# A selective-scan tower on one core: two of a slot's 48 state products go from GpSimd to VectorE

## The chip, the cores and the metric

The kernel runs on one core of one Trainium2 chip. The metric is the device time of one execution in microseconds; the median of three executions is 12189.17 us (12187.38 to 12189.84). In the text DVE is VectorE, POOL is GpSimd, ACT is ScalarE, PE is TensorE (PEld its weight loads) and SP is the engine that issues most of the transfers.

## The reference, cut to what matters

An embedding, two Mamba blocks, a third Mamba-like block, a mixture of three attention experts, a windowed attention with 12 heads and an MLP follow each other, all on 128 sequences of 128 tokens with 192 channels. The change touches the selective scan alone, which all three Mamba blocks contain (384 inner channels, 16 states):

```python
deltaA = jnp.exp(delta[..., None] * A)
dBu = delta[..., None] * Bm[:, :, None, :] * u[..., None]
...
_, h = jax.lax.associative_scan(comb, (deltaA, dBu), axis=1)
y = jnp.einsum('bldn,bln->bld', h, Cm)
return y + u * D
```

For every channel and state, a recurrence runs over the tokens; the result h is multiplied by C ("weighed") and summed over the 16 states.

## The kernel before, in words

Sequences are taken in groups of four (512 columns), and two groups share a round, so there are 16 rounds. A round has 6 slots: slot k (0 to 5) is one Mamba block of one of the two groups. A slot has 48 beats, one for each pair of state n (0 to 15) and channel block m (0 to 2, 128 channels each); beat x is state x // 3, block x % 3. Each beat has these steps on 128x512 tiles:

- POOL makes the input of the scan, `state <- w * bw` (L726), three beats ahead.
- ACT makes the decay, `exp(delta * A)`, into one of two PSUM banks dA (L869), two beats ahead. It has to wait until the bank's last user, two beats before, is done (`wait_decays_bank`).
- DVE runs the scan (L1096). For block 0 the result goes into the dA bank, and DVE weighs it at once, `state <- dA * cw` (L1106). For blocks 1 and 2 it stays in the state tile, and POOL weighs it, `state <- state * cw` (L734), two beats later.
- PE adds the weighed state into y_sum by a product with the identity (L434), three beats later. POOL's L726 of 12 beats later, which overwrites the tile, waits for that.

The `cw` and `bw` rows are broadcast from DRAM by SP, three rows in rotation; SP's `load_outputs` waits for the weighing of the row before the one that it overwrites. Every engine's stream is written out in program order, with semaphores between the engines. Between the beats stands other work: the preparation of the next slot (norm, input projection, convolution, softplus; `before`, with the norm's statistics on DVE around beats 8 and 9, its small POOL steps at beats 10 (`NORM_VAR`) and 12 (`NORM_STEP`), and four DVE products L1172 to L1175 at beats 30, 33 and 39), the closing of the slot before (`post`), and the tail of an earlier group (`experts`, `heads`, `mlp`), whose attention units take three beats each and whose DVE steps (L1188, L1196 to L1201, L1209, L1110, L1230) stand behind the scan of their beat. The first round has no tail. In a beat DVE's order is scan, weighing, `post`, `before`, tail; POOL's is L726, L734, `before`, tail.

The last rounds repeat the earlier ones almost to the instruction: slot starts of one round are found again about 741 us later. The rows below are from the round that starts at 7406.2 us, whose slots begin at 7406.2, 7536.2, 7651.2, 7777.2, 7909.8 and 8027.2 us, unless another is named.

## Time and profile before

| | |
|---|---|
| device time, median of three | 12189.17 us |
| profiled execution, its own device time | 12176.7 us |
| its span, first to last instruction | 12174.9 us |
| PE busy | 10120.2 us, 83% |
| POOL busy | 9878.7 us, 81% |
| DVE busy | 9171.8 us, 75% |
| ACT busy | 7224.2 us, 59% |
| granted TensorE clock, mean | 0.917 |

A row of the groups gives an engine's busy time in one line of the code, its mean in ns, then the idle time of the engine just before these instructions and what ended most of it. Many idle microseconds before an instruction say that it came late, not that it holds up anyone; for that one has to see who waits for it.

### The profile page before, as it was taken

How to read it: one execution, taken by the hardware profiler on the slowest of the kernel's cores; microseconds unless marked ns; L12 is line 12 of the kernel's file. 1: busy time of each engine (PE TensorE's matmuls, PEld its weight loads, DVE VectorE, ACT ScalarE, POOL GpSimd, SP SyncE). 2: the span in 40 equal slices, each digit the busy share in tenths (PEclk: the TensorE clock that was granted, in tenths of full speed). 3: DMA queues.
4: the chain of work that ended last, by engine and by line, in shares of the span. 5: the costliest groups of instructions: out<-in, count | busy, mean ns of one | idle time of the engine just before them, and what ended most of it. 6: DMA issues, size and time to landing. Idle time of an engine off the chain costs nothing. (4 is left out here: it accounts for less than half of the span.)

```text
span 12174.9 us, 153265 instructions
## 1 busy us (share of the span) xinstructions
PE 10120.2 (83%) x33042; PEld 5283.5 (43%) x33042; DVE 9171.8 (75%) x12055; ACT 7224.2 (59%) x12941; POOL 9878.7 (81%) x9216
## 2 busy tenths in 40 slices
PE   5788888888888888888888888888888888888887
PEld 2244444443444444444444444434444444444446
DVE  6777877777777777777878777777777777778771
ACT  4556565655666566666565666656665666665653
POOL 6988888878888888887888888788888888878870
PEclk8899999999999999999999999999999999999996
DMA  3222222222222222222222222222222222222220
GB/s 80 80 73 70 75 71 71 72 69 74 70 73 72 70 71 73 72 74 66 75 70 73 73 70 73 68 74 71 72 72 70 72 73 72 74 66 75 69 68 3
DMA packets 493046, 855.55 MB, mean 70 GB/s; under 512 B 71002, under 2 KB 92224, under 8 KB 492000
## 3 DMA queue, kind: packets, MB, share of 16 engines
q1 hardware_dynamic: 485472, 830.98, 23.0%
q0 software_dynamic: 6528, 13.38, 0.7%
q8 instruction: 320, 5.24, 0.2%
q14 instruction: 726, 5.95, 0.2%
HBM read 825.20 MB, written 18.94 MB: 69 GB/s over the span
## 5 line engine op out<-in xcount | busy, mean ns | idle before, releaser
L726 POOL TENSOR_TENSOR state<-w,bw 128x512 f32<-128x512 f32 x4611 | 5796.8, 1271 | 142.9 <-PE y_sum L434 107.9
L434 PE MATMUL y_sum<-state,ident 128*128 128x512 f32 x9216 | 5000.2, 650 | 427.5 <-POOL state L734 278.5
L734 POOL TENSOR_TENSOR state<-state,cw 128x512 f32<-128x512 f32 x3072 | 3907.7, 1272 | 1340.0 <-DVE state L1096 1338.6
L869 ACT ACTIVATE dA<-delta,decay 128x512 f32<-128x512 f32 x4610 | 3171.5, 690 | 2722.7 <-DVE state L1096 1591.5
L1096 DVE TENSOR_TENSOR_SCAN state<-dA,state 128x512 f32<-128x512 f32 x3072 | 3658.5, 1211 | 587.7 <-ACT dA L869 557.8
L434 PEld LDWEIGHTS y_sum<-state,ident 128*128 128x128 f32 x9216 | 1682.3, 205 | 1933.3 <-issue 1155.2
L1096 DVE TENSOR_TENSOR_SCAN dA<-dA,state 128x512 f32<-128x512 f32 x1536 | 1866.1, 1215 | 238.0 <-ACT dA L869 204.1
L409 PE MATMUL side<-xT,in_w 96*128 96x512 f32 x2328 | 1216.3, 648 | 224.3 <-DVE u L1161 138.2
L1106 DVE TENSOR_TENSOR state<-dA,cw 128x512 f32<-128x512 f32 x1536 | 1063.0, 692 | 160.7 <-DVE dA L1096 0.5
L1188 DVE TENSOR_REDUCE least<-side 128x4 f32<-128x512 f32 x480 | 329.8, 687 | 842.5 <-PE side L562 787.7
L1161 DVE SCALAR_TENSOR_TENSOR u<-side,conv_w,u 128x508 f32<-128x508 f32 (+2 forms) x873 | 647.5, 742 | 376.5 <-ACT u L933 355.9
L409 PEld LDWEIGHTS side<-xT,in_w 96*128 96x128 f32 x2328 | 458.1, 205 | 917.0 <-issue 607.0
L504 PEld LDWEIGHTS outputs<-vv,probsT 128*128 128x128 f32 x3840 | 540.8, 209 | 309.0 <-issue 197.5
L562 PE MATMUL side<-qk 32*128 32x128 f32 x3072 | 460.4, 291 | 140.2 <-ACT probs L983 55.6
L983 ACT ACTIVATE probs<-side,least 128x128 f32<-128x128 f32 x1920 | 543.0, 367 | 51.0 <-DVE least L1188 50.8
L562 PEld LDWEIGHTS side<-qk 32*128 32x128 f32 x3072 | 388.3, 194 | 403.9 <-issue 329.1
L504 PE MATMUL outputs<-vv,probsT 128*128 128x17 f32 (+1 forms) x3840 | 537.7, 276 | 25.7 <-ACT probsT L851 22.7
L403 PE MATMUL side<-ident,mixed 128*96 128x128 f32 x1280 | 234.9, 316 | 350.8 <-ACT mixed L907 330.7
L445 PEld LDWEIGHTS side<-out_w,gate 128*128 128x128 f32 x2304 | 379.7, 190 | 137.2 <-issue 103.2
L445 PE MATMUL side<-out_w,gate 128*128 128x192 f32 x2304 | 411.6, 329 | 26.4 <-ACT probs L983 17.2
L489 PEld LDWEIGHTS side<-ident,probs 128*128 128x128 f32 x1920 | 259.5, 158 | 384.3 <-issue 227.1
L464 PE MATMUL side<-u,x_w 128*44 128x512 f32 x582 | 298.5, 653 | 144.9 <-ACT u L944 144.9
(160 smaller groups left out, 10908.6 us busy)
## 6 DMA issues: line engine op xcount, KB each, us to landing
bw<-bc_dram SPq DMA_DIRECT2D x1539, 256.0 KB, 3.2
cw<-bc_dram SPq DMA_DIRECT2D x1537, 256.0 KB, 3.2
out_dram<-ht SPq DMA_DIRECT2D x32, 384.0 KB, 2.8
bc_dram<-x_dbl SPq DMA_DIRECT2D x97, 64.0 KB, 1.6
fetched<-in_emb_dram,rows_now POOLq DMA_INDIRECT x136, 3.5
in_w<-in_in_w_dram SPq DMA_DIRECT2D x1, 1152.0 KB
in_w<-in_in_w_dram SPq DMA_DIRECT2D x1, 576.0 KB
out_w<-in_out_w_dram SPq DMA_DIRECT2D x1, 576.0 KB
```

The lines of the kernel that those rows point to most:

```text
L409: ins = pe.matmul(tile[0:m, :], weight(k), src[0:KC, k, :], start=k == 0, stop=k == CH - 1)
L434: pe.matmul(y_sum[m][:, :], ident[:, :], state[n % HRS][:, m, :], start=False, stop=n == NS - 1, skip_group_check=True).then_inc(summed, 1)
L445: ins = pe.matmul(tile[:, (b % 2) * C:(b % 2 + 1) * C], gate[s][:, m, b * T:(b + 1) * T], out_w[:, l, m, :], start=m == 0, stop=m == MB - 1)
L504: ins = pe.matmul(outputs[:, at * width:(at + 1) * width], probsT[(t0 + a) % 2][:, b, :], vv[:, b, a * width:(a + 1) * width], start=True, ...
L562: ins = pe.matmul(tile[:, at], qk[rows_, g, at], qk[rows_, HGS + g, at], start=True, stop=True)
L726: pool.tensor_tensor(state[n % HRS][:, m, :], w[s][:, m, :], bw[row % ROWS][:, :], ALU.mult).then_inc(in_ready, 1)
L734: pool.tensor_tensor(state[n % HRS][:, m, :], state[n % HRS][:, m, :], cw[row % ROWS][:, :], ALU.mult).then_inc(weighed, 1)
L869: act.activation(decays_bank(k, ("scan", x))[:, :], delta[s][:, m, :], ACT.Exp, scale=decay[:, l, m, n:n + 1]).then_inc(exp_ready, 1)
L983: ins = act.activation(probs[(t0 + a) % 2][:, b, :], tile[:, b * P:(b + 1) * P], ACT.Exp, bias=least[:, (t0 + a) % UNITS, b:b + 1], scale= ...
L1096: dve.tensor_tensor_scan(out=tile[:, :] if m < DW else to, data0=tile[:, :], data1=to, initial=0.0, op0=ALU.mult, op1=ALU.add).then_inc(sc ...
L1106: dve.tensor_tensor(state[n % HRS][:, m, :], tile[:, :], cw[row % ROWS][:, :], ALU.mult).then_inc(first_weighed, 1)
L1161: ins = dve.scalar_tensor_tensor(out=acc[:, :, lag:T], in0=x[:, :, 0:T - lag], scalar=conv_w[:, l, m, 3 - lag:4 - lag], in1=acc[:, :, lag: ...
```

## The change

Of the 48 products of a slot, DVE weighed 16 (block 0) and POOL 32. Now DVE also weighs block 1 of states 3 and 11, which are beats 10 and 34, so that DVE has 18 and POOL 30. The scans of these two beats write into the dA bank instead of the state tile, ACT's decays of beats 12 and 36 wait for DVE's product instead of the scan, and the waits of PE, SP and ACT count by the new shares. Over 96 slots 192 products change engines.

```diff
@@ -112,8 +112,18 @@
     GATHER = 16 * SEQS
     HRS, ROWS = 4, 3
 
-    DW = 1
-    PW = MB - DW
+
+    BLOCK1 = (3, 11)
+    BY_DVE = tuple(x % MB == 0 or (x % MB == 1 and x // MB in BLOCK1) for x in range(BEATS))
+    DVE_BEFORE = tuple(sum(BY_DVE[:x]) for x in range(BEATS + 1))
+    DVE_WEIGHS, POOL_WEIGHS = DVE_BEFORE[BEATS], BEATS - DVE_BEFORE[BEATS]
+
+    def weighed_by_dve(k, x):
+        return k * DVE_WEIGHS + DVE_BEFORE[x]
+
+    def weighed_by_pool(k, x):
+        return k * POOL_WEIGHS + x - DVE_BEFORE[x]
+
     SIDE, DECAYS = 2, 2
     TAIL_UNITS = E + H
 
@@ -425,10 +435,10 @@
                     return
                 _, s, l = group_of(k)
                 n, m = divmod(x, MB)
-                if m < DW:
-                    pe.wait_ge(first_weighed, upto(i, SLOTS * NS * DW, (k * NS + n) * DW + m + 1))
+                if BY_DVE[x]:
+                    pe.wait_ge(first_weighed, upto(i, SLOTS * DVE_WEIGHS, weighed_by_dve(k, x + 1)))
                 else:
-                    pe.wait_ge(weighed, upto(i, SLOTS * NS * PW, (k * NS + n) * PW + m - DW + 1))
+                    pe.wait_ge(weighed, upto(i, SLOTS * POOL_WEIGHS, weighed_by_pool(k, x + 1)))
                 if x == first_sum[m]:
                     pe.wait_ge(seeded, upto(i, SLOTS * MB, k * MB + m + 1))
                 pe.matmul(y_sum[m][:, :], ident[:, :], state[n % HRS][:, m, :], start=False, stop=n == NS - 1,
@@ -648,9 +658,10 @@
             def load_outputs(k, n):
                 _, s, _ = group_of(k)
                 row = k * NS + n
-                sp.wait_ge(first_weighed, upto(i, SLOTS * NS * DW, (row + 1 - ROWS) * DW))
+                k_, n_ = divmod(row + 1 - ROWS, NS)
+                sp.wait_ge(first_weighed, upto(i, SLOTS * DVE_WEIGHS, weighed_by_dve(k_, n_ * MB)))
                 sp.sem_inc(gate_sp, 1)
-                sp.wait_ge(weighed, upto(i, SLOTS * NS * PW, (row + 1 - ROWS) * PW))
+                sp.wait_ge(weighed, upto(i, SLOTS * POOL_WEIGHS, weighed_by_pool(k_, n_ * MB)))
                 sp.sem_inc(gate_sp, 1)
                 sp.dma_start(cw[row % ROWS][:, :], scratch[s:s + 1, 1, n, :].broadcast_to([P, N])).then_inc(cw_loaded[row % ROWS], 16)
 
@@ -728,7 +739,7 @@
             def weigh(k, x):
                 n, m = divmod(x, MB)
                 row = k * NS + n
-                if m == DW:
+                if BY_DVE[x - 1]:
                     pool.wait_ge(cw_loaded[row % ROWS], upto(i, 16 * SLOTS * NS // ROWS, 16 * (row // ROWS + 1)))
                 pool.wait_ge(scanned, upto(i, SLOTS * BEATS, k * BEATS + x + 1))
                 pool.tensor_tensor(state[n % HRS][:, m, :], state[n % HRS][:, m, :], cw[row % ROWS][:, :], ALU.mult
@@ -787,7 +798,7 @@
                         if part != "last" and k_ >= 0:
                             make_input(k_, x)
                         k_, x = behind(k, beat, 2)
-                        if x % MB >= DW and (scanned_before(part, k) if k_ < k else k >= 0) and (k_ < 0 or scans(part)):
+                        if not BY_DVE[x] and (scanned_before(part, k) if k_ < k else k >= 0) and (k_ < 0 or scans(part)):
                             weigh(k_, x)
                         if part != "last":
                             before(k, beat)
@@ -855,8 +866,8 @@
                 n, m = divmod(x, MB)
                 if kind == "soft":
                     act.wait_ge(delta_set, upto(i, SLOTS * MB, (k + 1) * MB + x + 1))
-                elif m < DW:
-                    act.wait_ge(first_weighed, upto(i, SLOTS * NS * DW, (k * NS + n) * DW + m + 1))
+                elif BY_DVE[x]:
+                    act.wait_ge(first_weighed, upto(i, SLOTS * DVE_WEIGHS, weighed_by_dve(k, x + 1)))
                 else:
                     act.wait_ge(scanned, upto(i, SLOTS * BEATS, k * BEATS + x + 1))
 
@@ -1093,7 +1104,7 @@
                 dve.wait_ge(in_ready, upto(i, SLOTS * BEATS, k * BEATS + beat + 1))
                 dve.wait_ge(exp_ready, upto(i, SLOTS * BEATS, k * BEATS + beat + 1))
                 tile = decays_bank(k, ("scan", beat))
-                dve.tensor_tensor_scan(out=tile[:, :] if m < DW else to, data0=tile[:, :], data1=to, initial=0.0,
+                dve.tensor_tensor_scan(out=tile[:, :] if BY_DVE[beat] else to, data0=tile[:, :], data1=to, initial=0.0,
                                        op0=ALU.mult, op1=ALU.add).then_inc(scanned, 1)
 
             def weigh(k, n, m):
@@ -1292,7 +1303,7 @@
                     for beat in range(BEATS):
                         if k >= 0 and scans(part):
                             scan(k, beat)
-                            if beat % MB < DW:
+                            if BY_DVE[beat]:
                                 weigh(k, *divmod(beat, MB))
                         if posts(part, k):
                             post(k, beat)
```

On DVE in slot 4, the program stands as follows around beat 34 before. SCALAR_TENSOR_TENSOR at L1096 is the scan of a beat, and REGISTER_ALU rows only set up a wait.

```order
L1174 TENSOR_TENSOR dA1<-dA1,delta1 128x512
L1078 REGISTER_ALU
L1175 TENSOR_TENSOR w1<-dA1,u 128x512
L1093 REGISTER_ALU
L1096 SCALAR_TENSOR_TENSOR state3<-dA0,state3 128x512
L1083 REGISTER_ALU
L1110 TENSOR_TENSOR ht1<-ht1,side1 128x384
L1093 REGISTER_ALU
L1096 SCALAR_TENSOR_TENSOR state3<-dA1,state3 128x512
```

And so of the change at the same place (its line numbers are 11 higher):

```order
L1185 TENSOR_TENSOR dA1<-dA1,delta1 128x512
L1089 REGISTER_ALU
L1186 TENSOR_TENSOR w1<-dA1,u 128x512
L1104 REGISTER_ALU
L1107 SCALAR_TENSOR_TENSOR dA0<-dA0,state3 128x512
L1117 TENSOR_TENSOR state3<-dA0,cw0 128x512
L1094 REGISTER_ALU
L1121 TENSOR_TENSOR ht1<-ht1,side1 128x384
L1104 REGISTER_ALU
L1107 SCALAR_TENSOR_TENSOR state3<-dA1,state3 128x512
```

One product more stands between the scan of beat 34 and the tail's addition of `side1` into `ht1`. On POOL in slot 5 the stretch from the input of beat 14 to the norm's step of the next slot reads before:

```order
L726 TENSOR_TENSOR state0<-w1,bw0 128x512
L725 REGISTER_ALU
L726 TENSOR_TENSOR state1<-w1,bw1 128x512
L733 REGISTER_ALU
L734 TENSOR_TENSOR state3<-state3,cw2 128x512
L746 TENSOR_TENSOR step<-var,root 128x4
L702 REGISTER_ALU
L747 TENSOR_TENSOR step<-step,root 128x4
```

And of the change:

```order
L737 TENSOR_TENSOR state0<-w1,bw0 128x512
L736 REGISTER_ALU
L737 TENSOR_TENSOR state1<-w1,bw1 128x512
L757 TENSOR_TENSOR step<-var,root 128x4
L713 REGISTER_ALU
L758 TENSOR_TENSOR step<-step,root 128x4
```

POOL's product of beat 10 no longer stands ahead of the norm's step; the same holds at beat 12 of every slot, and the product of beat 34 is gone from beat 36.

## Rows read from the trace of the kernel before

**Rows 1.** The page: busy time of each engine, share of the span, instructions.
```profile
PE 10120.2 (83%) x33042; PEld 5283.5 (43%) x33042; DVE 9171.8 (75%) x12055; ACT 7224.2 (59%) x12941; POOL 9878.7 (81%) x9216
```

**Rows 2.** Groups of the page: busy, mean ns | idle before, releaser.
```profile
L726 POOL TENSOR_TENSOR state<-w,bw 128x512 f32<-128x512 f32 x4611 | 5796.8, 1271 | 142.9 <-PE y_sum L434 107.9
L434 PE MATMUL y_sum<-state,ident 128*128 128x512 f32 x9216 | 5000.2, 650 | 427.5 <-POOL state L734 278.5
L734 POOL TENSOR_TENSOR state<-state,cw 128x512 f32<-128x512 f32 x3072 | 3907.7, 1272 | 1340.0 <-DVE state L1096 1338.6
...
L1096 DVE TENSOR_TENSOR_SCAN state<-dA,state 128x512 f32<-128x512 f32 x3072 | 3658.5, 1211 | 587.7 <-ACT dA L869 557.8
...
L1096 DVE TENSOR_TENSOR_SCAN dA<-dA,state 128x512 f32<-128x512 f32 x1536 | 1866.1, 1215 | 238.0 <-ACT dA L869 204.1
...
L1106 DVE TENSOR_TENSOR state<-dA,cw 128x512 f32<-128x512 f32 x1536 | 1063.0, 692 | 160.7 <-DVE dA L1096 0.5
```

**Rows 3.** Timeline of DVE, slot 5, beats 34 to 37: start us, us, instruction.
```profile
8120.71 2.33 DVE L1096 TENSOR_TENSOR_SCAN state<-dA,state 128x512 f32<-128x512 f32 x2
8122.96 1.21 DVE L1096 TENSOR_TENSOR_SCAN dA<-dA,state 128x512 f32<-128x512 f32 x1
8124.27 0.69 DVE L1106 TENSOR_TENSOR state<-dA,cw 128x512 f32<-128x512 f32 x1
8124.87 0.68 DVE L1188 TENSOR_REDUCE least<-side 128x4 f32<-128x512 f32 x1
```

**Rows 4.** Timeline of DVE, slot 1, beats 10 and 11.
```profile
7559.58 2.34 DVE L1096 TENSOR_TENSOR_SCAN state<-dA,state 128x512 f32<-128x512 f32 x2
```

**Rows 5.** Timeline of DVE, slot 2, beat 34.
```profile
7749.81 0.16 DVE L1196 RECIPROCAL rden<-outputs 128x4 f32<-128x4 f32 x1
```

**Rows 6.** Timeline of DVE, slot 4, beat 10.
```profile
7930.07 1.23 DVE L1096 TENSOR_TENSOR_SCAN state<-dA,state 128x512 f32<-128x512 f32 x1
7931.21 0.53 DVE L1110 TENSOR_TENSOR ht<-ht,side 128x384 f32<-128x384 f32 x1
```

**Rows 7.** Timeline of all engines, slot 4, beats 34 to 36; [idle before <-releaser].
```profile
8003.30 0.53 DVE L1110 TENSOR_TENSOR ht<-ht,side 128x384 f32<-128x384 f32 x1
...
8003.97 1.96 PE L409 MATMUL side<-xT,in_w 96*128 96x512 f32 x4 [1.30 <-DVE ht L1110]
...
8007.13 2.48 POOL L726 TENSOR_TENSOR state<-w,bw 128x512 f32<-128x512 f32 x2
8007.24 1.23 DVE L1096 TENSOR_TENSOR_SCAN dA<-dA,state 128x512 f32<-128x512 f32 x1 [1.78 <-ACT dA L869]
...
8008.58 0.69 DVE L1106 TENSOR_TENSOR state<-dA,cw 128x512 f32<-128x512 f32 x1
```

**Rows 8.** Timeline of DVE, slot 0, the tail's step behind beat 36.
```profile
7512.29 0.69 DVE L1188 TENSOR_REDUCE least<-side 128x4 f32<-128x512 f32 x1 [0.33 <-PE side L562]
```

**Rows 9.** Timeline of DVE, slot 2, the tail's step behind beat 11.
```profile
7677.18 0.17 DVE L1230 TENSOR_REDUCE small<-side 128x4 f32<-128x12 f32 x1 [0.85 <-PE side L518]
```

**Rows 10.** Timeline of POOL, slot 4 beat 42 to slot 5 beat 12.
```profile
8017.44 1.26 POOL L734 TENSOR_TENSOR state<-state,cw 128x512 f32<-128x512 f32 x1 [0.79 <-DVE state L1096]
...
8052.59 2.49 POOL L726 TENSOR_TENSOR state<-w,bw 128x512 f32<-128x512 f32 x2
8055.04 1.26 POOL L734 TENSOR_TENSOR state<-state,cw 128x512 f32<-128x512 f32 x1
```

**Rows 11.** Timeline of ACT, slot 5, beats 13 to 15.
```profile
8055.47 0.69 ACT L869 ACTIVATE dA<-delta,decay 128x512 f32<-128x512 f32 x1 [1.42 <-DVE state L1096]
8057.45 1.49 ACT L905 ACTIVATE w<-fetched,rstd 128x192 f32<-128x192 f32 x4 [1.29 <-POOL rstd L750]
```

**Rows 12.** Windows of the first round and two later ones: us, busy (x), PEclk, DMA.
```profile
99.60:748.70 649.10, 472.88 (x1084) 191.13 (x1085) 524.40 (x626) 356.54 (x580) 603.45 (x537) 0.88 0.27 80
...
6669.00:7406.20 737.20, 623.58 (x2062) 325.99 (x2062) 572.15 (x750) 449.40 (x806) 616.56 (x575) 0.93 0.25 72
7406.20:8147.20 741.00, 623.52 (x2062) 325.40 (x2062) 571.70 (x750) 449.13 (x806) 616.94 (x575) 0.93 0.25 72
```

## The prediction

> **What bounds the kernel now.** I read the page's busy line first. PE, POOL and DVE stand at 83, 81 and 75% [rows 1], so the shares name no bound, and the change looks like a relief: it takes products from the busier engine. The second view is the groups, read for who waits for whom. DVE's 4608 scans have 825.7 us of idle time ahead of them, and 761.9 us of it was ended by ACT's decays; the rows name no wait for POOL's inputs. POOL, on the other hand, is idle 1340.0 us before its weighing products, and 1338.6 us of that was ended by DVE's scan. PE waited 278.5 us for POOL's products, over 9216 matmul records, and POOL 107.9 us for PE [rows 2]. So POOL mostly follows DVE; it is late for someone only in places.
>
> The third view is the timeline around the twelve places of a round, beats 10 and 34 of six slots, followed from each instruction to whatever ended last before it: the instruction ahead on its engine, or the one that released its wait. Followed this way through a whole later round of 741 us, time goes mainly to DVE and PE in turn, then ACT; POOL has about 40 us of it, in one stretch.
>
> **What a product more costs DVE.** Where DVE does a scan, a product and the next instruction without a pause, 8124.87 - 8122.96 = 1.91 us pass from the scan's start to that instruction. Between the starts of two scans in a pair it is 2.33 - 1.21 = 1.12 us [rows 3]. The product thus costs 0.79 us; I take 0.78. That the scan now writes PSUM adds 1215 - 1211 = 4 ns [rows 2], nothing. The other end for this price is zero, where DVE has an idle gap right behind.
>
> Five of the twelve places have no such gap:
> - slot 5, beat 34: two scans, a third, a product and L1188 back to back [rows 3], in a run that goes on to the end of the slot;
> - slot 1, beat 10: scans 10 and 11 back to back [rows 4], in a run that ends only in the convolution, for which PE waits;
> - slot 2, beat 34: L1196 comes directly behind the scan [rows 5], in a run of over ten DVE instructions;
> - slot 4, beat 10: L1110 directly behind the scan [rows 6], then statistics and scan 12, whose bank ACT needs;
> - slot 4, beat 34: L1110 directly behind the scan. PE, idle for 1.30 us, waits for it; PE's L409 is awaited by ACT, and ACT's next decay by DVE, which stands idle for 1.78 us [rows 7].
>
> That is 5 x 0.78 = 3.90 us a round. At slot 0, beat 34, the unit's L1188 behind beat 36 waits 0.33 us for PE's scores [rows 8]; with the 0.08 us by which unpaused instructions overlap, 0.41 us are covered and 0.37 us come through. At slot 2, beat 10, the gate's L1230 waits 0.85 us for PE [rows 9]: covered, barely. The other five (slots 0, 3 and 5 at beat 10, slots 1 and 3 at beat 34) have more room than 0.78 us before DVE's next meeting with another engine; I take nothing. What is queued behind DVE's product everywhere are the next scan, ACT's decay of two beats later (it now waits for the product instead of the scan) and the tail's DVE step. Sum of costs: 4.27 us a round.
>
> **What a product less gives.** POOL's products in a row stand 2.49 - 1.26 = 1.23 us apart [rows 10]. From 8017.44 us on, POOL runs without a pause over the slot boundary to the product of beat 10 at 8055.04 us; behind that stand its norm steps, and ACT waits 1.29 us for the last of them [rows 10, 11]. So in slot 5 at beat 10 the product lies on the path. Its removal cannot give 1.23 us: ACT's instruction before, a decay that itself waited for DVE's scan [rows 11], comes 0.78 us later now, so 1.29 - 0.78 = 0.51 us are won, by the unpaused overlap 0.55. At the other eleven places of a round POOL waits for DVE a few products later, or nobody waits for it; nothing is won. SP's loads of cw wait for both engines' products of a row and have one condition in each relieved and delayed; they do not appear among the costly waits.
>
> **The first round** has no tail and is another case: POOL is busy 603.45 of 649.10 us, 93%, DVE 524.40 [rows 12]. There twelve products less are worth up to 12 x 1.23 = 14.8 us, less where POOL waits for just the scan that DVE's product delays. I take 12, between 0 and 14.8.
>
> **The sum.** 4.27 - 0.55 = 3.72 us in each of 15 rounds is 56 us; minus 12 for the first leaves +44 us. From the profiled execution's own 12176.7 us that gives 12220.7. The three timed runs have a median 12.5 us above it, so for the measured time I predict 12189.2 + 44 = **12233 us**, 0.36% slower. A measurement of this kernel tells about 0.2%, 24 us, from no change.
>
> A warning of the Trainium skill (Perfetto Trace Analysis, Optimizing Scalar/DVE Operations; SBUF — State Buffer, SBUF: two separate sides) speaks against moving work between these two: they share a port pair, and an instruction that holds it blocks the other. By such a lock each DVE product could hold POOL for 0.69 us. The trace shows none for this form: POOL's pair at 8007.13 takes 2.48 us, with DVE's scan and then its product at 8008.58 beside it [rows 7], against 2.49 alone [rows 10]. The page's own condition, two SBUF inputs, is not met either, since this product reads one of its two from PSUM.
>
> **Rivals.**
> - *GpSimd is the bound after all.* For it: 81% busy, PE's 278.5 us, the stretch in slot 5. If every removed product came off the path: 192 x 1.23 = 236 us, 11953 us. Against: POOL's 1338.6 us of waiting for DVE [rows 2]. It decides faster from the point where more than four of a round's twelve products lie on the path (4 x 1.23 = 4.9 us against 4.27). Chance 0.07; also for its partial forms, 12000 to 12164.
> - *TensorE's clock falls differently.* The same 2062 matmul records took 737.20 us in one round and 741.00 in the next [rows 12], which is as large as my effect per round. The granted clock changes between 1.2 and 2.4 GHz after pauses and busy stretches, and the change shifts both. If the tail rounds, most of which take about 741 us, all fell to the short form, about 11 x 3.6 = 40 us would be given back: 12193 us, no change. Chance 0.18, and 0.05 that it goes beyond this to faster. It can equally add 15 us or more, which the range has. The Trainium skill (TensorE: Matmul & The Clock Gate, What's actually happening) holds the low clock for the default that activity lifts; the two rounds agree with a clock that hangs on when PE pauses, and by this rule alone nobody can say which way.
> - *All twelve places are exposed,* since small gaps are used up by other delays: 12 x 0.78 = 9.4 us a round, 140 in all, minus 12: 12317 us. For it: slot 2's gap exceeds the price by 0.07 us alone [rows 9]. Chance 0.12.
> - *Everything is covered.* DVE is idle for a quarter of the span [rows 1]; then only the first round's 12 us show: 12177 us. Against: five places without a gap. Chance 0.05.
> - My forecast, 12205 to 12265: 0.53.
>
> **How the numbers follow.** Faster by over 0.2% are the first rival and the clock's further 0.05: 0.12. Within 0.2% are the clock and the covered case: 0.23. Slower are my forecast and the exposed places: 0.65. The third rival's partial forms fill what lies between 12265 and 12317, about half of it up to 12300. A range of 12180 to 12300 therefore leaves out 0.12 below and 0.06 above.
>
> **What would show it.** In the profile after: DVE's busy time up by about 192 x 0.69 = 133 us, POOL's down by 192 x 1.27 = 244 us, with POOL's idle time growing by more than it sheds; slots 1, 2, 4 and 5 longer by 0.8, 0.8, 1.6 and 0.2 us, slot 3 as it was, the first round shorter by some 12 us. I am wrong if the tail rounds do not become longer while PE's clock is as before; if they differ by more than 4 us from 744.5 us with other low-clock stretches, the clock decided it.

## The result: 0.74% slower

| | before | changed |
|---|---|---|
| device time, median | 12187.62 us (6 runs) | 12278.23 us (6 runs) |
| changed / before, with 95% interval | | 1.0074, 1.0061 to 1.0086 |
| span of the profiled execution | 12174.9 us | 12277.9 us |
| its mean granted TensorE clock | 0.917 | 0.902 |

The changed kernel takes 91 us more. The forecast was 44 us more, the range reached to 12300, and the likeliest case ended at 12265. So the measured time lies in the range, but in the part between 12265 and 12300 that the prediction gave to partial forms of another case.

The page's busy line and the row of the granted clock (tenths, 40 slices of the span):

```profile
PE 10284.9 (84%) x33042; PEld 5368.0 (44%) x33042; DVE 9258.8 (75%) x12247; ACT 7222.5 (59%) x12941; POOL 9651.7 (79%) x9024
...
PEclk8899999999999999999999999998999999999996
```

The groups that answer to [rows 2]:

```profile
L737 POOL TENSOR_TENSOR state<-w,bw 128x512 f32<-128x512 f32 x4611 | 5799.7, 1271 | 247.1 <-PE y_sum L444 212.4
L444 PE MATMUL y_sum<-state,ident 128*128 128x512 f32 x9216 | 5070.4, 658 | 373.2 <-POOL state L745 250.2
L745 POOL TENSOR_TENSOR state<-state,cw 128x512 f32<-128x512 f32 x2880 | 3653.4, 1269 | 1520.0 <-DVE state L1107 1517.5
...
L1107 DVE TENSOR_TENSOR_SCAN state<-dA,state 128x512 f32<-128x512 f32 x2880 | 3432.6, 1211 | 552.5 <-ACT dA L880 541.0
...
L1117 DVE TENSOR_TENSOR state<-dA,cw 128x512 f32<-128x512 f32 x1728 | 1195.5, 692 | 167.3 <-DVE dA L1107 0.5
```

Against [rows 1] DVE has 192 instructions and 87.0 us more, POOL 192 instructions and 227.0 us less. POOL did not use its relief: its idle time ahead of the weighing products grew from 1340.0 to 1520.0 us, that ahead of the inputs from 142.9 to 247.1. And one number moves that the change does not touch: PE has the same 33042 records and is busy 164.7 us longer. A matmul of `y_sum` reads the same operands and takes 658 ns instead of 650. PE did nothing more, it ran more of its work at the lower of its two clocks.

### Where in a round the time came

Windows by slot for one later round. Before first, slots 0 to 5 (us, busy of each engine, PEclk):

```profile
7406.20:7536.20 130.00, 109.55 (x385) 60.29 (x386) 94.38 (x119) 77.38 (x149) 105.45 (x100) 0.89 0.25 70
7536.20:7651.20 115.00, 101.07 (x345) 55.77 (x345) 92.17 (x117) 76.02 (x131) 100.25 (x94) 0.94 0.25 71
7651.20:7777.20 126.00, 103.89 (x316) 51.88 (x314) 100.95 (x153) 70.54 (x128) 99.85 (x99) 0.91 0.24 71
7777.20:7909.80 132.60, 114.73 (x440) 64.41 (x440) 93.73 (x114) 82.58 (x164) 104.77 (x92) 0.94 0.22 67
7909.80:8027.20 117.40, 97.00 (x284) 47.85 (x283) 89.82 (x113) 71.36 (x111) 98.55 (x92) 0.93 0.26 74
8027.20:8147.20 120.00, 97.29 (x297) 45.21 (x297) 100.64 (x142) 71.25 (x126) 108.07 (x103) 0.94 0.28 78
```

Changed: the first round, a whole later one, and its six slots:

```profile
97.20:737.20 640.00, 484.50 (x1081) 192.53 (x1082) 532.46 (x638) 356.84 (x580) 589.16 (x525) 0.85 0.26 81
...
7464.20:8211.40 747.20, 633.54 (x2062) 330.94 (x2062) 576.99 (x763) 448.74 (x807) 602.11 (x563) 0.91 0.23 71
7464.20:7594.70 130.50, 108.72 (x385) 59.42 (x386) 95.61 (x121) 77.39 (x150) 103.35 (x99) 0.91 0.23 70
7594.70:7712.20 117.50, 101.99 (x345) 56.22 (x345) 93.49 (x119) 75.87 (x131) 97.93 (x92) 0.94 0.22 70
7712.20:7839.10 126.90, 107.08 (x316) 54.35 (x314) 101.65 (x154) 70.61 (x128) 97.44 (x97) 0.87 0.23 71
7839.10:7971.30 132.20, 115.96 (x440) 64.83 (x440) 95.11 (x115) 82.65 (x164) 102.28 (x90) 0.93 0.22 67
7971.30:8091.50 120.20, 99.83 (x285) 49.59 (x284) 91.21 (x115) 71.46 (x111) 96.38 (x90) 0.91 0.23 72
8091.50:8211.40 119.90, 99.95 (x297) 46.52 (x297) 99.91 (x145) 70.75 (x126) 104.74 (x100) 0.91 0.25 76
```

The slots differ by +0.5, +2.5, +0.9, -0.4, +2.8 and -0.1 us, 6.2 in all. Over the 14 full later rounds the mean went from 739.8 us (they took 737.2 to 741.0) to 747.4 us (all within 0.8), so +7.6 a round where 3.72 were forecast. The profiled execution of before lies 11 us under its median (12176.7 to 12187.62) and that of the changed kernel near its own, so some 0.7 of it is this execution's luck, and 7 remain. The first round is 9.1 us shorter; 12 were forecast. In the round of 747.20 us PE is busy 10.0 us longer than in that of 741.00 [rows 12] for the same 2062 records, and its mean clock is 0.91, not 0.93.

**The change's own steps** can be read apart from this. I compared the start of every scan, measured from its round's start, with that of the same scan before. From beat 10 to 11 the distance grows by 0.7 to 0.8 us in every slot but slot 3, and from beat 34 to 35 in slots 0, 2, 4 and 5; at the other three places it is 0.3 or less. In slots 0 and 2 the growth of beat 10 is gone again within four beats, and at slot 2, beat 34, and slot 4, beat 10, 0.4 to 0.5 of it is won back about eight beats later. Slot 4, beat 10, is the clearest. Timeline of DVE, changed kernel:

```profile
7991.61 1.23 DVE L1107 TENSOR_TENSOR_SCAN dA<-dA,state 128x512 f32<-128x512 f32 x1
7992.87 0.69 DVE L1117 TENSOR_TENSOR state<-dA,cw 128x512 f32<-128x512 f32 x1
7993.48 0.55 DVE L1121 TENSOR_TENSOR ht<-ht,side 128x384 f32<-128x384 f32 x1
7993.94 1.22 DVE L1107 TENSOR_TENSOR_SCAN state<-dA,state 128x512 f32<-128x512 f32 x1
```

From the scan of beat 10 to the tail's addition 1.87 us pass, where [rows 6] have 1.14: 0.73 us for the product. In slot 5 the stretch behind POOL is gone as forecast. Timeline of ACT at the place of [rows 11]:

```profile
8121.30 0.69 ACT L880 ACTIVATE dA<-delta,decay 128x512 f32<-128x512 f32 x1 [1.42 <-DVE state L1107]
8121.93 1.48 ACT L916 ACTIVATE w<-fetched,rstd 128x192 f32<-128x192 f32 x4
```

The 1.29 us of waiting for POOL's `rstd` are zero, and the scans behind gain 1.4 us on what the product had cost at beat 10.

**The rest** sits where no instruction was moved. In slot 1 the scans fall behind by 2.5 us between beats 11 and 18 and win 0.9 back; in slot 2 they lose 2.2 by beat 7 and win 0.9 back; in slot 4 they lose 1.7 between beats 18 and 32. Two windows at these places, slot 1 and slot 4, in the changed kernel:

```profile
7626.00:7632.80 6.80, 6.04 (x14) 3.22 (x15) 4.54 (x5) 3.70 (x8) 6.80 (x7) 0.50 0.23 77
...
8045.80:8049.20 3.40, 3.40 (x5) 1.33 (x4) 2.23 (x4) 2.84 (x6) 0.88 (x1) 0.50 0.40 146
```

and both, at the same distance from the round's start, before:

```profile
7568.00:7574.80 6.80, 6.07 (x20) 2.57 (x18) 4.68 (x7) 4.14 (x7) 6.80 (x6) 1.00 0.21 77
...
7987.80:7991.20 3.40, 3.29 (x7) 0.78 (x5) 2.73 (x4) 3.01 (x3) 0.53 (x1) 1.00 0.00 0
```

In the first, PE is as busy before as after, but at clock 0.50 (1.2 GHz) the window holds 14 matmul records, at 1.00 (2.4 GHz) 20. Such stretches are new there, while others that stood before are gone. By the clock records of the two traces the low clock takes 130 us of this round, and 109 us of the one that starts at 7406.2 us before.

### The profile page after: what moved, and what is told of

Same layout as the page of the kernel before. It is cut to its first block and busy times, and to the rows that moved or that the text cites. A ratio compares the mean times of both kernels' runs of the same rounds, so it can differ in the third digit from the quotient of the medians.

```text
span 12277.9 us, 153415 instructions
## 1 busy us (share of the span) xinstructions
PE 10284.9 (84%) x33042; PEld 5368.0 (44%) x33042; DVE 9258.8 (75%) x12247; ACT 7222.5 (59%) x12941; POOL 9651.7 (79%) x9024
## 5 line engine op out<-in xcount | busy, mean ns | idle before, releaser
L737 POOL TENSOR_TENSOR state<-w,bw 128x512 f32<-128x512 f32 x4611 | 5799.7, 1271 | 247.1 <-PE y_sum L444 212.4
L444 PE MATMUL y_sum<-state,ident 128*128 128x512 f32 x9216 | 5070.4, 658 | 373.2 <-POOL state L745 250.2
L745 POOL TENSOR_TENSOR state<-state,cw 128x512 f32<-128x512 f32 x2880 | 3653.4, 1269 | 1520.0 <-DVE state L1107 1517.5
L1107 DVE TENSOR_TENSOR_SCAN state<-dA,state 128x512 f32<-128x512 f32 x2880 | 3432.6, 1211 | 552.5 <-ACT dA L880 541.0
L1107 DVE TENSOR_TENSOR_SCAN dA<-dA,state 128x512 f32<-128x512 f32 x1728 | 2100.5, 1216 | 218.8 <-ACT dA L880 212.3
L1117 DVE TENSOR_TENSOR state<-dA,cw 128x512 f32<-128x512 f32 x1728 | 1195.5, 692 | 167.3 <-DVE dA L1107 0.5
L455 PEld LDWEIGHTS side<-out_w,gate 128*128 128x128 f32 x2304 | 413.6, 204 | 150.5 <-issue 113.0
L455 PE MATMUL side<-out_w,gate 128*128 128x192 f32 x2304 | 442.4, 345 | 26.2 <-ACT probs L994 17.1
L474 PE MATMUL side<-u,x_w 128*44 128x512 f32 x582 | 328.3, 710 | 148.5 <-ACT u L955 148.5
```

Of the source, the lines that this page charges most:

```text
L444: pe.matmul(y_sum[m][:, :], ident[:, :], state[n % HRS][:, m, :], start=False, stop=n == NS - 1, skip_group_check=True).then_inc(summed, 1)
L455: ins = pe.matmul(tile[:, (b % 2) * C:(b % 2 + 1) * C], gate[s][:, m, b * T:(b + 1) * T], out_w[:, l, m, :], start=m == 0, stop=m == MB - 1)
L737: pool.tensor_tensor(state[n % HRS][:, m, :], w[s][:, m, :], bw[row % ROWS][:, :], ALU.mult).then_inc(in_ready, 1)
L745: pool.tensor_tensor(state[n % HRS][:, m, :], state[n % HRS][:, m, :], cw[row % ROWS][:, :], ALU.mult).then_inc(weighed, 1)
L1107: dve.tensor_tensor_scan(out=tile[:, :] if BY_DVE[beat] else to, data0=tile[:, :], data1=to, initial=0.0, op0=ALU.mult, op1=ALU.add).then_ ...
L1117: dve.tensor_tensor(state[n % HRS][:, m, :], tile[:, :], cw[row % ROWS][:, :], ALU.mult).then_inc(first_weighed, 1)
```

## The experiments

The theory: the change costs what its steps say, some 47 us (15 x 3.72 less 9 for the first round), and the other half of the 91 us is TensorE's clock, whose low stretches fall elsewhere once the beats shift. The rival: all of it is the change's own waits, at places that I took for covered. In the variants a table tells which products of which slot DVE does (`DVE_ADDED` to those of the kernel before, `DVE_LEFT` back to POOL). The edits are cut to the lines that matter, and each variant was timed five times or more. The kernel before, run beside them, had a median of 12188.14 us beside the four variants of "One cost at a time", 12187.67 beside the next four and 12186.36 beside the last four.

### One cost at a time

**DVE's cost alone.** POOL keeps all its products, and DVE does the two as well, into the PSUM bank instead of SBUF (699 ns on average against 692); its own are not used.

```diff
-                dve.tensor_tensor(state[n % HRS][:, m, :], tile[:, :], cw[row % ROWS][:, :], ALU.mult
+                dve.tensor_tensor(tile[:, :] if m else state[n % HRS][:, m, :], tile[:, :], cw[row % ROWS][:, :], ALU.mult
```

> VectorE does one product more at beats 10 and 34 of every slot (it multiplies the decays in the PSUM bank by cw, in place, and the result is not used); GpSimd keeps all of its 32 products. The output is as before. Theory A (VectorE's product costs 0.78 us wherever no gap follows it, and GpSimd's load hardly matters): 4.27 us in each of 15 rounds, little in the first, so +64 to +67 us on 12188; if what the change cost beyond the forecast also comes from VectorE's delay, by way of TensorE's low-clock stretches, up to +125. Theory B (the loss comes from GpSimd's side, its relief moving work about): clearly less, 0 to +40 us.

Measured: 12239.25 us, 1.004 (1.0026 to 1.0053), +51 us (32 to 65), under the 64 to 67 of theory A and over the 40 of theory B.

```profile
7449.70:8193.90 744.20, 629.14 (x2062) 328.30 (x2062) 579.62 (x762) 449.49 (x807) 617.23 (x575) 0.92 0.25 71
```

Its rounds take about 744.1 us, 4.3 over the mean of the profiled execution of before, where the five uncovered places and the half-covered one came to 4.27; the first round, with nothing taken from POOL, takes 653.3 (+4.2). By the medians it is less: (51 - 4.2) / 15 = 3.1 us a round.

**POOL's relief alone.** Nobody does the products of beats 10 and 34; PE waits for the scan there. Two of sixteen states enter `y_sum` unweighed in block 1.

```diff
+                if x in LEFT_OUT:
+                    pe.wait_ge(scanned, upto(i, SLOTS * BEATS, k * BEATS + x + 1))
-                if by_dve(k, x):
+                elif by_dve(k, x):
```

> GpSimd leaves out the products of beats 10 and 34 of every slot and nobody does them (these two states enter the sum unweighed); VectorE as before. Theory A: the first round gains about 12 us, each later one 0.55 to 1.23 us at slot 5, beat 10, together -20 to -33 us. Theory GpSimd-bound: up to 192 x 1.23 = -236 us. If the clock moves with any shift, by some 3 us a round either way: -75 to +25.

Measured: 12248.53 us, 1.005 (1.0036 to 1.0064), +60 us, although work was only taken away; every range named above ends at +25 or lower. Windows of the first round and of two later neighbours:

```profile
99.20:739.50 640.30, 479.41 (x1084) 193.33 (x1085) 524.51 (x627) 355.89 (x580) 589.19 (x525) 0.87 0.28 81
7459.70:8200.30 740.60, 625.35 (x2062) 327.37 (x2062) 572.63 (x750) 449.07 (x806) 602.17 (x563) 0.92 0.25 72
8200.30:8947.60 747.30, 634.63 (x2062) 332.70 (x2062) 572.68 (x750) 449.11 (x806) 601.92 (x563) 0.91 0.25 71
```

The first round gains 8.8 us, as in the changed kernel. The two later rounds have the same program and the same busy time of DVE, ACT and POOL; the one that is 6.7 us longer has PE busy 9.3 us longer, at a lower clock. Of its 14 full later rounds 12 take the 747.5 us of the changed kernel. DVE's product cannot be the cause, since there is none. This is the run that broke the rival.

**Half the change each.**

```diff
-    DVE_ADDED = {0: (10, 34), 1: (10, 34), 2: (10, 34), 3: (10, 34), 4: (10, 34), 5: (10, 34)}
+    DVE_ADDED = {0: (10,), 1: (10,), 2: (10,), 3: (10,), 4: (10,), 5: (10,)}
```

> Half of the change: VectorE takes beat 10 alone. Theory A by the places: 0.78 us at slots 1 and 4, minus 0.55 at slot 5, 1.01 us a round, 15 us, minus 6 for the first round: +9 us. From the trace after the change, where slot 1 grew by 2.8 us: with the clock's part +30 to +45 us. If all six places were exposed: 4.7 us a round, +64 us.

Measured: 12334.99 us, 1.0112 (1.0092 to 1.0132), +147 us: half of the change costs more than the whole, and more than any figure above. Its rounds took from 737 to 758 us; one of the longest:

```profile
5237.00:5994.80 757.80, 646.04 (x2063) 338.87 (x2062) 576.26 (x756) 449.52 (x807) 609.64 (x569) 0.90 0.24 70
```

With `(34,)` in place of `(10,)`:

> The other half: VectorE takes beat 34 alone. Theory A by the places: 0.37 us at slot 0 and 0.78 us at slots 2, 4 and 5, 2.71 us a round, 41 us, minus 6 for the first round: +35 us. With the clock's part as after the change up to +75 us. Theory A wants this half to cost more than the other; a cost that only counts products wants them equal.

Measured: 12246.0 us, 1.0047 (1.0033 to 1.0061), +58 us, within what was named with the clock's part; but theory A wanted this half to cost more than the other, and it costs 89 us less. 147 and 58 add up to 205, the whole change is 91. Waits that overlap would make the whole cheaper than the sum of its halves, but hardly cheaper than one of them; a clock whose low stretches are dealt anew by each shift can do this (argued, not shown by these two runs alone).

### A single product

At slot 4, beat 10, uncovered, priced 0.78 x 15 = 12 us:

```diff
+    DVE_ADDED = {4: (10,)}
```

> VectorE takes one product of a round alone: beat 10 of slot 4, a place on the path. By the products: 0.78 us a round, +12 us, 0.1%, hardly to be told from nothing; the first round gives back 1. By the clock theory the rounds settle on one of the few lengths already seen (about 737, 741, 744, 747.5, 754 us), so the kernel comes out at -50, 0, +50 or +100 us, and +12 us would be a coincidence.

Measured: 12270.47 us, 1.0067 (1.0054 to 1.0081), +82 us for 16 products of 0.69 us each, between two of the values named and far from +12. In the profiled execution, which at 12301.92 us was the longest of the five, most of the first six later rounds take 751 us, and then rounds of 752.4 and 742.6 us take turns. The longer one, and a stretch at its slots 0 to 1; then the same stretch before:

```profile
7485.80:8238.20 752.40, 639.21 (x2062) 335.54 (x2062) 572.76 (x751) 449.20 (x806) 616.18 (x574) 0.91 0.24 70
...
7600.90:7624.80 23.90, 23.90 (x66) 14.96 (x66) 14.60 (x17) 10.34 (x24) 17.54 (x15) 0.50 0.21 63
```

```profile
7521.30:7545.20 23.90, 23.84 (x109) 14.90 (x108) 20.29 (x25) 15.44 (x35) 21.67 (x19) 0.88 0.26 79
```

PE is busy without a break in both, with 66 matmul records at 1.2 GHz against 109, mostly at 2.4. The scans fall 7 us behind there, two slots after the one whose product was moved. The product itself shows as 0.8 us at beats 10 to 11 of slot 4.

The same product in slot 3, a covered place, `DVE_ADDED = {3: (10,)}`:

> VectorE takes one product of a round alone: beat 10 of slot 3, a place with a long gap behind, which both sides call covered. By the products: 0 (-1 us in the first round). By the clock theory a shift of one VectorE stretch and one GpSimd stretch by about a microsecond changes no pause of TensorE here, so also 0; a change of 20 us or more would say that even covered shifts reach the clock.

Measured: 12184.77 us, 0.9998 (0.9989 to 1.0007). This covered product costs nothing, and here the clock stays too: 0.915 as in the runs of before beside it.

### The other way round

POOL takes two products of block 0 a slot from DVE, beats 9 and 33:

```diff
+    DVE_LEFT = {0: (9, 33), 1: (9, 33), 2: (9, 33), 3: (9, 33), 4: (9, 33), 5: (9, 33)}
```

> The change turned round: GpSimd takes block 0 of states 3 and 11 (beats 9 and 33) from VectorE in every slot, so VectorE has 14 products and GpSimd 34. Theory A (VectorE is the bound where no gap follows): VectorE's chain loses 0.78 us at slots 1, 4 (beat 9) and 2, 3, 4, 5 (beat 33), about 4.7 us a round, 70 us less, but the first round grows by up to 15 us: -55 us. Theory GpSimd-bound: up to +236 us. Theory clock (the way TensorE's low-clock stretches fall decides more than the products): anything between, and rounds that sit on few values; +40 to +100 us although VectorE does less.

Measured: 12221.57 us, 1.0027 (1.0018 to 1.0036), +34 us, where theory A had -55; its first round takes 659.0 us, so some 10 us of it are there. Both directions lose. And at 17 places of a round alone, in slots 1 to 5:

```diff
+    DVE_LEFT = {1: (18, 21, 39), 2: (18, 33, 36, 39), 3: (18, 21, 27, 30, 33), 4: (12, 21, 33), 5: (27, 30)}
```

> GpSimd takes 17 of VectorE's block 0 products of a round, none in slot 0: beats 18, 21, 39 of slot 1; 18, 33, 36, 39 of slot 2; 18, 21, 27, 30, 33 of slot 3; 12, 21, 33 of slot 4; 27, 30 of slot 5, where the trace of the kernel before has VectorE on the path and GpSimd with time to spare. Theory A: up to 17 x 0.78 = 13 us a round; other paths lie close behind, so half of it: -100 us (-200 to -40). The clock can take back or add up to 7 us a round, 100 us. GpSimd-bound: +17 x 1.23 x 15 = +314 us at most.

Measured: 12158.73 us, 0.9982 (0.9973 to 0.9991), -29 us, less than the -200 to -40 of theory A, but faster than both kernels, at a mean clock of 0.908 against 0.915 of before beside it. So relief of DVE can come back in time, although PE runs slower.

### Filling TensorE's pauses

The test of the theory itself: take away PE's longest pauses, and leave the rest. PE gets 47 matmuls a round with zero weights, accumulated into `y_sum` (they add zeros), ahead of its ten longest waits.

```diff
+            AHEAD_OF_BEFORE = {(4, 13): 7, (5, 13): 5, (3, 13): 3, (2, 19): 3, (0, 23): 3, (2, 23): 3}
+            AHEAD_OF_TAIL = {(0, 9): 7, (2, 46): 8, (1, 41): 4, (2, 39): 4}
+
+            def keep_busy(count):
+                if part == "loop":
+                    for _ in range(count):
+                        pe.matmul(y_sum[1][:, :], zeros[:, :], out_w[:, :, :, :].rearrange("p l m c -> p (l m c)")[:, 0:N],
+                                  start=False, stop=False, skip_group_check=True)
```

> The kernel before, with 47 more matmuls a round on TensorE that add zeros to y_sum (zero weights, so the sums stay what they are), put ahead of the ten longest waits of TensorE in a round: 7 ahead of the 6.7-us waits of slots 0 and 4, 8 ahead of the 7.5-us one of slot 2, 3 to 5 ahead of the others. At 0.65 us each they are some 30 us of added work a round, all of it inside pauses if the clock is high. Theory (the losses of this series are stretches in which TensorE runs at its lower clock, and those follow its pauses): the low-clock time falls well below the 2012 us of the kernel before, the steps behind it come earlier, and the time falls by 50 us or more below 12188 although TensorE does 490 us more. Rival (where the low stretches fall has nothing to do with the pauses): low-clock time stays near 2012 us, the added matmuls reach past the waits where the clock is low, and the time rises by 0 to 100 us.

> The changed kernel with the same 47 matmuls a round at the same places. What counts is its time less that of the kernel before with the matmuls (same chip, same call). Theory (the change itself costs 3.7 us a round less 9 to 12 once, and the other half of its 91 us is the clock): with fewer low stretches to shift, the difference comes down towards +44 us. Rival (all 91 us are the change's own waits): the difference stays at 80 to 100 us.

> The kernel in which only slot 4's product of beat 10 goes to VectorE, with the same 47 matmuls a round. Without them it stood at +82 us, of which 12 are the product's own 0.78 us in each of 15 rounds. Theory (70 of the 82 are low-clock stretches that the shift sets off): with the matmuls the difference to the kernel before with the matmuls is 5 to 30 us. Rival (one product at this place costs 5 us a round by a wait that the walk along the chain missed): it stays near +80 us.

> The kernel in which GpSimd takes 17 of VectorE's products of block 0 in slots 1 to 5, the fastest so far (-30 us), with the same 47 matmuls a round. By the chain of the critical work it is some 119 us shorter than the kernel before with the clock taken out, and has lost 99 of them to low-clock stretches. Theory: with the matmuls the difference to the kernel before with the matmuls widens to -60 to -120 us. Rival (the 30 us are all that it is worth): the difference stays at -20 to -40 us.

| kernel | alone, less before | with the matmuls, us | ratio to before | less before with them | mean clock alone / with |
|---|---|---|---|---|---|
| before | 0 | 12142.04 | 0.996 (0.9947 to 0.9972) | 0 | 0.915 / 0.920 |
| changed | +91 | 12182.75 | 0.9996 (0.9987 to 1.0005) | +41 | 0.903 / 0.923 |
| slot 4, beat 10 | +82 | 12180.34 | 0.9994 (0.9985 to 1.0003) | +38 | 0.906 / 0.919 |
| DVE relieved | -29 | 12124.83 | 0.9944 (0.9931 to 0.9957) | -17 | 0.908 / 0.928 |

Clocks are means over the timed executions. A difference in the fifth column is uncertain by about 19 us (0.0009 and 0.00125 of the ratios, added in squares, are 0.00154 of 12186; for the last row it is 22), in the second by some 15.

How one pause looks. Before: the timeline of PE at slot 0, beat 9, and a window around it:

```profile
7430.47 1.08 PE L403 MATMUL side<-ident,mixed 128*96 128x128 f32 x4 [6.66 <-ACT mixed L907]
7431.34 1.92 PE L434 MATMUL y_sum<-state,ident 128*128 128x512 f32 x2
```

```profile
7428.00:7434.70 6.70, 4.24 (x11) 2.56 (x12) 6.01 (x9) 4.97 (x12) 6.43 (x9) 0.50 0.18 59
```

The same with the matmuls (a matmul of 512 columns is recorded as two):

```profile
7422.09 6.17 PE L595 MATMUL y_sum<-out_w,zeros 128*128 128x512 f32 x14
7429.17 0.64 PE L404 MATMUL side<-ident,mixed 128*96 128x128 f32 x4 [0.92 <-ACT mixed L920]
7429.64 1.02 PE L435 MATMUL y_sum<-state,ident 128*128 128x512 f32 x2
```

```profile
7422.00:7434.70 12.70, 11.74 (x34) 5.19 (x33) 11.26 (x18) 7.85 (x18) 11.07 (x19) 1.00 0.31 83
```

Without them PE stands idle for 6.66 us, and the clock falls to 0.50 before it starts again; the turn takes 1.08 us and the next sum 1.92. With them the pause is 0.92 us, the clock 1.00, and the same two take 0.64 and 1.02. Of the page of the kernel before with the matmuls, busy and the group of the added ones:

```profile
PE 10796.3 (89%) x34452; PEld 5585.1 (46%) x34452; DVE 9177.2 (75%) x12055; ACT 7229.6 (59%) x12941; POOL 9890.2 (81%) x9217
...
L595 PE MATMUL y_sum<-out_w,zeros 128*128 128x512 f32 x1410 | 639.4, 600 | 0.0
```

PE is busy 676 us more than in [rows 1], 639.4 of it with zeros (I had sized them at 490), and the kernel is 44 us faster, where 50 or more were expected. Added work cannot shorten a wait by itself; the faster clock for the work behind the pauses can, and the window above shows it. What I expected of the total of low-clock time was wrong, though: in the profiled execution it hardly moved (mean clock 0.918 against 0.917 before, both high for their kernel), and over the timed executions the clock rose from 0.915 to 0.920 alone. Yet no idle stretch of PE in the 14 full later rounds is longer than 2.6 us any more, where before each had at least six of over 3 us. So the low-clock time hangs on more than the long pauses, and what else is open. That time is lost where low clock meets work on the path, so that a mean over the kernel does not tell it, is my reading. What is shown is that a round with less low clock is shorter. In two rounds of this kernel, with the same matmuls, PE is busy 21.8 us less and the round takes 14.2 us less:

```profile
7404.90:8131.60 726.70, 647.88 (x2156) 334.74 (x2156) 570.78 (x751) 449.21 (x806) 617.24 (x575) 0.96 0.25 73
6664.00:7404.90 740.90, 669.67 (x2156) 347.18 (x2156) 572.96 (x750) 449.50 (x806) 617.13 (x575) 0.93 0.24 72
```

The changed kernel's distance to before falls from 91 to 41 us, the forecast's own sum being 44 to 47. That is as the theory said, and the fall of 50 is clear of its uncertainty (some 24). The 41 itself is not the change's cost with the clock taken out: with the matmuls the changed kernel runs at 0.923 and the kernel before at 0.920, so the clock still differs, and in the changed kernel's favour. For the single product, 82 becomes 38: the rival's 82 is excluded, and my 5 to 30 is missed, though 38 less its uncertainty reaches into it. For the relieved kernel I had expected the distance to widen to 60 or more, from a walk along the critical chain that took PE's low-clock time out. It came out at -17, near the -29 alone and not clear of zero. So that walk overrates what the clock hides, and I use it for nothing.

## Why the prediction held, and where it was off

- **DVE's price of 0.78 us, and its places:** the price is right, 0.7 to 0.8 us where a step shows, and zero at the covered place in slot 3. Their sum is a little high. DVE's product alone costs 4.3 us a round against 4.27 by its profile, but 3.1 by the medians, 1.9 to 4.1 with its interval, and this at a lower clock than before. What a step adds is partly won back in two of the five places (0.4 to 0.5 us each). No lock shows for these products: POOL's take 1269 ns against 1272 [rows 2] with 192 more of DVE's beside them. The reading for it ahead of the result was not clean, since beside the 2.49 us of [rows 10] that it calls alone DVE ran a product too, at 8052.64; the trace of before settles it, where POOL's L726 takes 1272 ns on average with a whole DVE product inside it (227 of them) and 1271 with none (3375).
- **The 0.55 us won in slot 5:** right; the wait of 1.29 us is gone, and the scans win 1.4 us after losing 0.8, so 0.6 net.
- **The first round, -12 us:** measured -9.1, and -8.8 with the relief alone. Mis-sized by 3 us; where in that round the rest goes I did not follow.
- **The sum, +44 us:** as a forecast of the time it was half of what came. The term of the sum that was mis-sized is TensorE's clock, taken as zero. What stands in its place is some 44 us (91 less 47), 3 us a later round, if the rest is as forecast, and up to some 60 if DVE's part is 3.1 us a round ((3.1 - 0.55) x 15 - 9 = 29). Both are by subtraction; no run measures the change with the clock held. That PE's clock takes part is shown: by PE's 164.7 us more for the same records, by POOL's relief alone at +60, and by the fall from 91 to 41. The text had the term as "TensorE's clock falls differently" and let it mostly give back ("12193 us"), because one round of before took 737.2 us and another 741.0. Those rows did not carry it: PE is busy 623.58 and 623.52 us in them, at a clock of 0.93 in both [rows 12]. It mentions "15 us or more" only as a margin.
- **The range:** it held partly by luck. The 12278 lie between 12265 and 12300, which the text filled with partial forms of "all twelve places are exposed"; the clock, to which the runs point, had its chance at and below 12193. And the case "everything is covered", counted as inside the range, stood at 12177, below its lower end.
- **The other variants:** nine without the added matmuls were timed, the changed one among them: in eight the mean clock fell by 0.006 to 0.015, in one (slot 3) it stayed, and in none did it rise. Only the relieved one of the eight was faster all the same. That the kernel before stands at a favourable arrangement of its low stretches, so that most shifts can only lose, fits all of this and is not shown.
- **What was to be seen:** DVE busy +87 us, not +133, and POOL -227, not -244. DVE's group of products did grow by 132.5 us (1063.0 to 1195.5); 57 us were shed by two lines that the change doesn't touch (below), and 13 added by a third behind them. POOL's group shed 254 us (3907.7 to 3653.4), but instructions in a row overlap in the trace, and the busy line counts an overlap once. Slots 1, 2, 4 and 5 changed by +2.5, +0.9, +2.8 and -0.1 where 0.8, 0.8, 1.6 and 0.2 were named. The 747.4 us of the later rounds are 2.9 from the forecast's 744.5, so the text's own limit of 4 us was not passed, and yet about half of the time came with the clock: the limit was set too wide.
- **The rivals:** GpSimd as the bound is out, since with its products taken away altogether only the first round got faster and the kernel lost 60 us. "Everything is covered" (12177) is out by the result. "All twelve places are exposed" came nearest in time of the others (12317); in its full form it is out, by the covered product in slot 3 and by DVE's product alone, which cost at most 4.3 us a round of its 9.4.

The Trainium skill (TensorE: Matmul & The Clock Gate, What's actually happening) says that "the ramp penalty is <1% of a typical kernel span". It says this of the warm-up at a kernel's start, and a forecast must not carry it over to a kernel like this one. Here the mean clock of 0.917 means that (1 - 0.917) / 0.5 = 17% of the span had the low clock, spread over all of it, and moving one product changed the time by 0.67%. That activity releases the clock, as the same section says, agrees with the window that stands at 1.00 once the pause is filled; that the total of low-clock time hardly moved when all the long pauses went shows that more is at work than these pauses.

What stays open: how the 91 us divide between the change's own steps and the clock, which of PE's pauses matter (ten were filled together), what holds the clock low where no long pause is left, and whether the single product's 38 us hold more than its own 12.

## What to carry to other kernels

On a kernel where TensorE pauses regularly, the granted clock is a term of the sum for any change of tenths of a percent, of either sign. Its size can't be read ahead from the rounds of the kernel before: their lengths differ by up to 3.8 us, but PE is busy 623.3 to 623.6 us in 13 of the 14 full later ones. After the change the sign is plain, 633.4 to 634.3 us for the same work. For a range, the shifts tried here are the measure: variants whose own cost was put between -100 and +67 us came out between -29 and +147. Time a variant together with one whose pauses are filled by harmless matmuls; how far the difference moves shows that the clock takes part, and the difference that survives is the change's own only where the two clocks are alike. Filling the pauses is also a gain by itself here: 0.4%, and 0.56% with the relieved table, at 12124.83 us the fastest kernel of this study.

## What was not expected of the hardware

- DVE's 32 TENSOR_SCALAR of `qk` wait for POOL inside their own duration. Before, the timeline of DVE at slot 5 of a round, and of POOL beside it:

```profile
7355.45 5.09 DVE L1266 TENSOR_SCALAR qk<-qk,ec_w,ec_b 64x512 f32<-64x512 f32 x1
```

```profile
7356.56 1.26 POOL L734 TENSOR_TENSOR state<-state,cw 128x512 f32<-128x512 f32 x1
7357.79 2.48 POOL L726 TENSOR_TENSOR state<-w,bw 128x512 f32<-128x512 f32 x2
```

and in the changed kernel:

```profile
7413.22 2.34 DVE L1277 TENSOR_SCALAR qk<-qk,ec_w,ec_b 64x512 f32<-64x512 f32 x1
```

  The shortest of them takes 0.54 us. Before, 16 of the 32 took about 5.1, and all but the shortest one ended 0.28 us behind the end of a POOL instruction; 7357.79 + 2.48 = 7360.27, and DVE's ended at 7360.54. In the changed kernel POOL's order around them is another, and 15 of the 16 long ones take 2.3. With 2.8 us less there the scans of slot 5 win 1.8 us, and give them back within three beats. The Trainium skill (SBUF — State Buffer, Who interferes with whom) says that a `tensor_scalar` can take the port pair that GpSimd uses, and that the later one then waits until the other is done; the trace agrees with it for this form in that DVE's waits, but 5.1 us are four of POOL's instructions and not one. So the port lock fits what this instruction does, and does not show for the product that was moved. A shift of POOL's order can change DVE's time by 2.8 us at one instruction. The two lines (L1266 and L1251, another TENSOR_SCALAR) lost 37 and 20 us of busy time, which are the 57 above; L1267 behind them gained the 13.

- The time of one and the same program follows the clock from run to run. The changed kernel with the added matmuls ran twelve times, among them 12149.68 us at a mean clock of 0.927, 12184.91 us at 0.922 and 12219.71 us at 0.919; a line through all has about 8.3 us for each 0.001. The kernel before, alone, stays within 12173 and 12190 us in 27 executions. Between kernels that line does not hold: the relieved one is faster than before at a lower clock.
- Taking work off POOL alone cost 0.5%, one product of 0.69 us a round cost 0.67%, and 43 us of useless matmuls a round (639.4 us in all) gained 0.4%.
- Rounds of one program settle on a few lengths. Without the added matmuls 737.2, 740.6, 744.1, 747.5, 751.0, 754.3 and 757.8 us come back again and again, each about 3.4 us above the one before, or two take turns whose mean is such a length, as 742.6 and 752.4 with the single product. All 14 full later rounds of the changed kernel lie within 0.8 us of each other, at 747.4. So a cost of 3.7 us a round need not show as itself: here most rounds of 740.6 became 744.1 with DVE's product alone and 747.5 with the change. Why the lengths are so spaced is not shown.
